# Perceiver block: where the second batch's heads are made, when two linear-attention tiles are turned, and the order of the last experts

## What was changed

GpSimd no longer makes heads: VectorE makes all of the second batch's, tiles 4 and 5 before its loop over tiles, tile 6 in the round of tile 0 and tile 7 in that of tile 1. GpSimd starts on the low parts of `w_qkv` when all heads are made. TensorE turns tiles 0 and 1 of linear attention right behind the products of tiles 6 and 7 of that stage. In the last stage the inputs of unit 15 are made before the results of unit 13, where they stood behind them, and VectorE puts the additions of unit 13 between the products of unit 15 and the low part of these. The semaphores `late_rec`, `late_heads` and `late_sums` are gone from the list of names.

```diff
@@ -339,7 +339,6 @@
         WC_FROM, WC_EVERY = 12, 8
         HEADS_FROM, HEADS_EVERY = 6, 5
-        POOL_TILES = (TT - 2, TT - 1)
@@ -530,14 +529,7 @@
-            pool.wait_ge(s["late_rec"], 1)
-            for n, t in enumerate(POOL_TILES):
-                us = slice(H, 2 * H)
-                head = heads_of(t)
-                nc.gpsimd.tensor_tensor(head, sums_of(t, slice(0, DH)), sums_of(t, slice(LOW, OC)), ALU.add).then_inc(s["late_sums"], 1)
-                pool.wait_ge(s["late_sums"], n + 1)
-                nc.gpsimd.tensor_tensor(head, head, sum_rec[:, us, t % LT:t % LT + 1].broadcast_to([P, H, DH]), ALU.mult)\
-                    .then_inc(s["late_heads"], 1)
+            pool.wait_ge(s["heads_ready"], TT)
             for part in range(3):
@@ -1250,10 +1242,10 @@
             split_heads(0)
             split_heads(1)
-            reciprocals(1).then_inc(s["late_rec"], 1)
-            dve.wait_ge(s["late_rec"], 1)
-            add_sums(LT)
-            finish_heads(LT)
+            link(reciprocals(1))
+            for t in (LT, LT + 1):
+                add_sums(t)
+                finish_heads(t)
             for t in range(TT):
@@ -1265,9 +1257,9 @@
                 else:
                     statistics(t)
-                if t == 0:
-                    add_sums(LT + 1)
-                    finish_heads(LT + 1)
+                if t < LT - 2:
+                    add_sums(LT + 2 + t)
+                    finish_heads(LT + 2 + t)
                 if t == TT - 2:
@@ -1388,10 +1380,14 @@
                 nc.vector.tensor_tensor(fft[:, i % 2], psum[:, 2 + i % 2, :], fft[:, i % 2], ALU.mult)\
                     .then_inc(s["ffn_s"], 1)
+
+            def products_low(i):
+
                 dve.wait_ge(s["ffn_s_hi"], i + 1)
                 low_part(ffs_lo[:, i % 2], fft[:, i % 2], ffs_hi[:, i % 2]).then_inc(s["ffn_s_split"], 1)
             expert_products(0)
+            products_low(0)
@@ -1424,7 +1420,11 @@
                     split_expert((i + 5) // 2)
                 expert_products(i)
-                add_experts(i - 1)
+                if i == E * B - 1:
+                    add_experts(i - 2)
+                products_low(i)
+                if i != E * B - 2:
+                    add_experts(i - 1)
             add_experts(E * B - 1)
@@ -1709,10 +1709,7 @@
             def turn_heads(t):
-                if t in POOL_TILES:
-                    pe.wait_ge(s["late_heads"], t - POOL_TILES[0] + 1)
-                else:
-                    pe.wait_ge(s["heads_ready"], t + 1)
+                pe.wait_ge(s["heads_ready"], t + 1)
                 if t >= 2:
@@ -1801,6 +1798,15 @@
                 last.then_inc(s["state_mm"], 1)
             pe.wait_ge(s["state_done"], 2 * DC)
+            def turn_linear(t):
+
+                pe.wait_ge(s["la_done"], t + 1)
+                if t >= 2:
+                    pe.wait_ge(s["la_split"], t - 1)
+                for c in range(DC):
+                    last = nc.tensor.transpose(psum[:, 4 + t % 2, c * P:(c + 1) * P], la[:, t, c * P:(c + 1) * P], ident[:])
+                last.then_inc(s["la_tp"], 1)
+
             for t in range(TT):
@@ -1809,6 +1815,8 @@
                                             start=True, stop=True)
                 last.then_inc(s["la_mm"], 1)
+                if t >= TT - 2:
+                    turn_linear(t - (TT - 2))
@@ -1824,15 +1832,10 @@
                                parts(feat_hi, feat_lo, slice(b * L, (b + 1) * L)), s["logit_rows"])
-            for t in range(TT):
-                pe.wait_ge(s["la_done"], t + 1)
-                if t >= 2:
-                    pe.wait_ge(s["la_split"], t - 1)
-                for c in range(DC):
-                    last = nc.tensor.transpose(psum[:, 4 + t % 2, c * P:(c + 1) * P], la[:, t, c * P:(c + 1) * P], ident[:])
-                last.then_inc(s["la_tp"], 1)
-                if t:
-                    project(t - 1)
+            for t in range(2, TT):
+                project(t - 2)
+                turn_linear(t)
+            project(TT - 2)
             transpose_tokens(2, 0)
@@ -1886,9 +1889,12 @@
             expert_in(1, 1)
             for i in range(2, E * B):
-                expert_out(i - 2)
+                if i < E * B - 1:
+                    expert_out(i - 2)
                 expert_in(i, 0)
                 expert_in(i, 1)
+
+            expert_out(E * B - 3)
             expert_out(E * B - 2)
```

More of the change, by code:

```diff
@@ L262, in perceiver_block @@
             max_scores max_read shift_cols shift_tp shift_ready shift_loaded shift_final xT_tp xT_copied
-            scores_ready exp_done lo_ready prob_slot_free out_slot_free whole_read whole_folded whole_slot_free heads_ready sums_done late_rec late_heads late_sums wc_moved x_back0 x_back1
+            scores_ready exp_done lo_ready prob_slot_free out_slot_free whole_read whole_folded whole_slot_free heads_ready sums_done wc_moved x_back0 x_back1
             wqkv_loaded0 wqkv_loaded1 wqkv_loaded2 wproj_loaded wc_high wc_split concat_tp concat_copied concat_split concat_mm concat_added ffnw_loaded bias_loaded
```

## What the kernel has to compute

```python
def xattn(q, c, w_q, w_kv, w_concat):            # q 2x512x512, c 2x8192x512
    qh = heads(q @ w_q)                          # 16 heads of 32
    k, v = split(c @ w_kv)
    prob = softmax(qh @ k.T / sqrt(32))
    return join_heads(prob @ v) @ w_concat
def attn(x, w_qkv, b_qkv, w_proj, b_proj):       # linear attention, 16 heads
    q, k, v = split(x @ w_qkv + b_qkv)
    q, k = elu(q) + 1, elu(k) + 1
    out = (q @ (k.T @ v)) / (q @ sum(k) + 1e-8)
    return join_heads(out) @ w_proj + b_proj
def ffn(x, gate_w, Wu, Wv, Wo):                  # 8 experts, inner width 128
    w, topi = top2_softmax(x @ gate_w)
    Y = (silu(x @ Wu) * (x @ Wv)) @ Wo           # for each expert
    return sum_of_selected(Y, topi, w)
x = x + xattn(layernorm(x), ctx, ...)
x = x + attn(layernorm(x), ...)
x = x + ffn(layernorm(x), ...)
```

## The kernel as it stood

| what | value |
|---|---|
| time, median of 3 runs | 1510.92 us (1509.41 to 1511.12) |
| profiled execution: its own time, its span | 1510.98 us, 1509.2 us |
| TensorE matmul busy | 1479.0 us (98%) |
| VectorE, ScalarE, GpSimd busy | 1336.0 us (89%), 1141.1 us (76%), 57.0 us (4%) |
| chain that ended last | PE 87%, DVE 9%, ACT 2% |
| head multiplications on VectorE (L1209, 6): shortest, median, longest | 681, 683, 4936 ns |
| granted clock, mean | 0.993 |

### One profiled run, no edit

The page is one execution under the profiler, slowest core; times in us unless marked ns, Lnnn a source line. Parts: engine busy times, 40 slices in busy tenths (PEclk is TensorE's granted clock), DMA queues, the critical chain, the costliest instruction groups (busy, mean ns, idle before and its releaser), DMA issues.

```text
span 1509.2 us, 43017 instructions
## 1 busy us (share of the span) xinstructions
PE 1479.0 (98%) x19458; PEld 1000.1 (66%) x19458; DVE 1336.0 (89%) x1069; ACT 1141.1 (76%) x1356; POOL 57.0 (4%) x56
## 2 busy tenths in 40 slices
PE   9999799999999999999999999999999989999998
PEld 6676466666666666666666666666666678877876
DVE  3857999999999999999999999999999975685655
ACT  3455699999999999999999999999999943144111
POOL 1010400000000000000000000000000050000000
PEclk9999899999999999999999999999999999999999
DMA  9848230000000000003000000000000110320001
GB/s 356 289 138 240 48 91 2 3 2 2 2 2 2 2 3 2 2 2 106 2 2 2 3 2 2 2 2 2 2 3 2 33 74 1 79 89 0 0 1 56
DMA packets 39053, 62.54 MB, mean 41 GB/s; under 512 B 3346, under 2 KB 14674, under 8 KB 38482
## 3 DMA queue, kind: packets, MB, share of 16 engines
q1 hardware_dynamic: 38868, 59.76, 12.2%
HBM read 51.27 MB, written 2.10 MB: 35 GB/s over the span
## 4 chain that ended last, share of the span: by engine, by line
PE 87%; DVE 9%; ACT 2%; issue 1%; DMA 0%; DVEq 0%; ACTq 0%
PE psum L1656 29%; PE psum L1705 28%; PE psum L1451 11%; PE psum L1674 7%; PE psum L1479 4%; PE psum L1492 3%; DVE arena L1185 3%; DVE late_parts L935 1%; PE psum L1863 1%; PE psum L1865 1%; PE psum L1864 1%; ACT arena L705 1%; ACT arena L563 1%; DVE bn L901 1%; DVE arena L1322 0%
## 5 line engine op out<-in xcount | busy, mean ns | idle before, releaser
L1185 DVE TENSOR_TENSOR arena<-arena 128x2048 bf16<-128x2048 f32 (+1 forms) x456 | 1010.3, 2286 | 9.3 <-ACT arena L705 9.0
L705 ACT ACTIVATE arena<-psum 128x1024 f32<-128x1024 f32 x1024 | 960.8, 1033 | 60.7 <-PE psum L1656 60.7
L1705 PEld LDWEIGHTS psum<-arena 128*128 128x128 bf16 x14560 | 566.4, 98 | 218.3 <-DVE arena L1185 4.2
L1656 PE MATMUL psum<-arena 98*128 98x512 f16 x2048 | 614.1, 381 | 5.0 <-ACT arena L705 3.5
L1705 PE MATMUL psum<-arena 128*128 128x65 f16 x14560 | 593.8, 194 | 0.7 <-DVE arena L1185 0.7
L1451 PE MATMUL psum<-late_parts 128*128 128x512 f32 x864 | 206.2, 394 | 6.3 <-DVE resid L1247 3.7
L1656 PEld LDWEIGHTS psum<-arena 98*128 98x128 f16 x2048 | 130.6, 98 | 108.1 <-ACT arena L705 102.1
L1451 PEld LDWEIGHTS psum<-late_parts 128*128 128x128 f32 x864 | 161.8, 189 | 41.8 <-DVE late_parts L1235 3.9
L1674 PE MATMUL psum<-arena,resid 128*33 128x512 f32 x448 | 118.8, 609 | 0.0
L951 DVE COPY arena<-psum 128x1024 f32<-128x1024 f32 x32 | 39.1, 1222 | 54.6 <-PE psum L1479 54.4
L871 ACT ACTIVATE arena<-psum 128x512 f32<-128x512 f32 x16 | 9.6, 598 | 92.1 <-PE psum L1451 92.1
(11 more groups left out here) (192 smaller groups left out, 712.5 us busy)
## 6 DMA issues: line engine op xcount, KB each, us to landing
arena<-in_ctx_dram SPq DMA_DIRECT2D x32, 1024.0 KB, 7.6
arena<-in_L_attn_w_qkv_dram SPq DMA_DIRECT2D x3, 1024.0 KB, 9.5
resid<-in_x_dram SPq DMA_DIRECT2D x4, 512.0 KB, 9.4
arena<-arena SPq DMA_DIRECT2D x8, 256.0 KB, 4.6
arena<-in_L_ffn_Wu_dram SPq DMA_DIRECT2D x8, 256.0 KB, 5.2
arena<-in_L_ffn_Wv_dram SPq DMA_DIRECT2D x8, 256.0 KB, 5.3
arena<-in_L_ffn_Wo_dram SPq DMA_DIRECT2D x2, 1024.0 KB, 8.1
out_dram<-resid SPq DMA_DIRECT2D x8, 256.0 KB, 2.1
```

The costliest lines, as they stand in the source:

```text
L705: nc.scalar.activation(place_of(g), psum[:, sl:sl + 2, :].rearrange("p a n -> p (a n)"), ACT.Exp, scale=SCALE).then_inc(s["exp_done"], 1)
L1185: nc.vector.tensor_tensor(prob_lo[:, first - 1:first - 1 + size].rearrange("p a n -> p (a n)"), both, hi, ALU.subtract).then_inc(s["lo_rea ...
L1656: last = nc.tensor.matmul(psum[:, 2 * (g % 2) + a, :], kparts[0:3 * DH + 2, first:first + P], qparts[0:3 * DH + 2, b * H + h, :], start=Tr ...
L1705: mm = nc.tensor.matmul(psum[:, 4 + n % 2, t * OC:(t + 1) * OC], lhs, v, start=first and a == 0 and t == 0 and part == 0, stop=False, skip ...
```

## Measured

Run time stayed within half a per cent, down by 0.16%.

The changed kernel takes 1508.02 us (median of 14 runs, 1506.9 to 1511.2) against 1511.01 us before (14 runs, 1509.41 to 1511.6): ratio 0.9984, 95% interval 0.9977 to 0.999. That is 3.0 us faster, where 8.9 us were forecast; 1508.02 lies above the range that ended at 1505.5.

The account below looks back on a forecast made before the run. The prediction took TensorE to bound the kernel, with three places where it waits for VectorE: −5.3 + 0.3 − 3.9 = −8.9 us, giving 1502.0 us, range 1499.5 to 1505.5.

Parts of the forecast that it names:

- the heads: Concat stage: with GpSimd waiting for all heads, the fourth concat loses its wait and slow matmuls, 3.74 + 1.55 = 5.3 us saved.
- linear attention: First projection still waits for VectorE's split of tile 0; four transposes delay the division of tile 7 a little: +0.3 us.
- the end: Last stage: unit 15's inputs start earlier, VectorE's last additions run nearly unbroken to 1502.8 against 1506.74: −3.9 us.
- the head multiplication of 4.94 us: Concat stage: VectorE's multiplication, slow while GpSimd subtracted weights, should return to 0.68 us once GpSimd waits for all heads.
- harmless once they came later: Concat stage: GpSimd's weights come later but are needed about 10 us after they are ready; no cost was added.

## Afterwards

### Why the prediction was wrong

**What the time was made of.** The prediction added −5.3 us for the heads, +0.3 for linear attention and −3.9 for the end, and came to 1502.0 us; 1508.02 us were measured, 3.0 less than the 1511.01 before. The main cause of the measured outcome is that the new order of the last stage brought its gain and the heads' part (VectorE makes all heads, GpSimd subtracts its weights after them) brought none, because VectorE's wait for GpSimd came back at another operation: TensorE lost 3.71 us of waiting and 1.56 us of slower matmuls there, as it had lost 3.74 and 1.55 before. The new order of the last stage alone took 1506.61 us, 4.3 less than the 1510.9 of the kernel before, and the heads' part alone took 1512.35 us, 1.4 more. The 5.9 us between forecast and measurement are mostly the heads' term of 5.3; another 0.8 lie outside the profiled span, for which the forecast had no term, and the end gave 0.4 more than forecast.

**The step that failed.** The prediction read the head multiplication of 4.94 us as a wait for GpSimd's weight subtraction, and that was right: with GpSimd idle it took 0.69 us. It then took the subtractions as harmless once they came later, because their results are needed some 10 us afterwards. This is the step that failed, a cost put at nothing: it asked when GpSimd's work is due, and not which VectorE operations would run beside it in its new place. Two subtractions now fill the stretch from 1219.2 to 1228.4 us, and a small step of the next layer norm, the addition of epsilon to four variances, falls into it: 4.18 us for an operation that takes 0.17 us elsewhere, ending with GpSimd. The root of the variances, the next copy of turned heads, their split and the addition to the residual stand behind it, so TensorE waited 3.71 us before the seventh concat (a tile's heads times `w_concat`) and ran its twelve matmuls in 4.56 us instead of 3.00. Before the change it had waited 3.74 us and taken 4.57 us at the fourth. The wait had not gone but moved.

**That this is the cause** is shown by moving GpSimd alone. With its second and third subtraction held back until the means and deviations are through, and nothing else changed, the kernel took 1501.80 us, 6.2 less than the changed kernel: the addition took 0.17 us and the concat behind it started without a wait and took 3.00 us. Of the 6.2 us, 5.5 lie between the first concat and the turning behind the seventh (27.52 us in the changed kernel, 22.02 here), 0.5 lie outside the span (2.63 and 2.15 us), and 0.2 weren't placed. This kernel comes to the forecast 1502.0 us within 0.2, and its trace, set against that of the kernel before, gives the terms one by one: 5.6 us less in the concat stage (forecast 5.3), 0.16 more in linear attention (0.3), 4.15 less in the end (3.9). So the sizes were right within 0.3 us each, and only the first wasn't to be had from the change as it stands. That the whole agrees to 0.2 us is partly luck: the terms give 9.6 us, 9.1 were measured, and 0.3 of the rest lie outside the span.

**How VectorE waits.** Cutting each subtraction into four pieces of 1.25 us left GpSimd as busy, but the addition took 1.32 us instead of 4.18, and the kernel 1503.70 us. So this VectorE operation waits for the GpSimd instruction that is running and then goes ahead of what GpSimd still has to do; it isn't slowed by a sharing of bandwidth, since GpSimd worked on without a break (10.02 us for eight pieces) while the addition took no more than a piece's time. The Trainium skill, page "SBUF — State Buffer", section "SBUF: two separate sides", states such a lock: the port pair that the two engines share is "an exclusive lock, not a bandwidth split", taken for the whole instruction by whichever of a GpSimd operation and a VectorE operation of certain kinds (two inputs from SBUF, against a GpSimd operation that reads SBUF, or a mode that uses both ports) starts first. The trace agrees, with 4.18 us behind a whole subtraction and 1.32 us behind a piece.

**The clock** is a part of the loss. In the four microseconds behind the wait the granted clock was 0.57 of full speed in the kernel before and in the changed one, so most of them ran at the lower of its two levels (1.2 and 2.4 GHz). The stretches are 4 us of the timeline; the columns are busy us (instructions) of PE, PEld, DVE, ACT and POOL, then the clock, the DMA share and GB/s. The kernel before:

```profile
1218.00:1222.00 4.00, 0.29 (x3) 0.06 (x2) 3.96 (x4) 2.47 (x2) 3.20 (x2) 1.00 0.00 0
1222.00:1226.00 4.00, 3.98 (x11) 3.18 (x12) 2.54 (x4) 0.00 (x0) 3.43 (x1) 0.57 0.00 0
```

The changed kernel:

```profile
1227.00:1231.00 4.00, 0.30 (x3) 0.08 (x2) 3.08 (x6) 1.48 (x3) 1.36 (x1) 1.00 0.41 131
1231.00:1235.00 4.00, 3.99 (x11) 3.15 (x12) 2.63 (x4) 4.00 (x6) 0.00 (x0) 0.57 0.00 0
```

The kernel with GpSimd held back, at the same place:

```profile
1227.00:1231.00 4.00, 4.00 (x24) 3.28 (x23) 3.10 (x6) 4.00 (x6) 4.00 (x1) 1.00 0.40 131
1231.00:1235.00 4.00, 3.94 (x23) 3.10 (x21) 3.65 (x7) 2.90 (x5) 0.38 (x1) 1.00 0.00 0
```

In this kernel, without the wait of 3.7 us, there is no drop.

**Linear attention** was forecast at +0.3 us, because earlier turning can't move a split that VectorE makes after its last division, while the transposes delay that division's input. The distance from the state products to the first projection grew from 21.54 to 21.70 us, +0.16, in the two traces, and was 21.70 again with GpSimd held back; no run tried this part alone.

**The end** was forecast at −3.9 us and gave −4.3 when it was the only change. The step was right: with unit 15's inputs moved ahead, its products are ready while TensorE still makes results, so that VectorE's last twelve additions run without a pause, and TensorE has neither the wait of 2.4 us before the last results nor the lower clock in them. In the kernel before, the granted clock was 0.50 from 1502 to 1505 us:

```profile
1501.38 0.47 PE L1863 MATMUL psum<-late_parts 128*128 128x512 f32 x1 [2.37 <-DVE resid L1377]
...
1503.54 0.63 PE L1863 MATMUL psum<-late_parts 128*128 128x512 f32 x1
```

In the changed kernel it was 1.00 from 1497 to 1500 us:

```profile
1499.34 0.39 PE L1866 MATMUL psum<-late_parts 128*128 128x512 f32 x1
```

**What stays open.** The heads' part alone came out 1.4 us slower, and the traces show no loss in the concat stage: the state products behind it start at 1308.63 us, against 1308.64 before. Of the 1.4 us, 0.8 lie outside the span: a run's own time less its span was 1.83 us (median) in the kernel before and 1.81 with the new order of the end alone, but 2.62 with the heads' part alone and 2.63 in the changed kernel. It fell to 2.15 and 2.14 in the two kernels in which only GpSimd's subtractions were held back or cut, so it goes with GpSimd's program; why wasn't tried. The other 0.6 us lie in the last stage, which the heads' part doesn't touch: from the inputs of unit 2 to those of unit 14 the trace takes 101.24 us (from 1381.47 to 1482.71) instead of 100.61 (1381.51 to 1482.12), and nearly every unit 8.42 us instead of 8.37. The changed kernel, which has the same heads' part, took 8.37 us for them in its trace, so that part by itself doesn't bring it; what makes a unit longer stays open.

### What to carry to other kernels

When work of GpSimd is moved in time, list the VectorE operations in the stretch where it lands, the four-element ones too, and ask of each whether it is of a kind that waited here (an operand in PSUM spared it, but operands in SBUF alone didn't mean a wait) and who waits behind it. A slow operation that is cured by moving its rival is only cured if the rival has somewhere to go: here holding GpSimd back until the small statistics were done (6.2 us) or shorter GpSimd instructions (4.3 us) turned a change of 3.0 us into one of 9.1 and 7.2 us. At the end of the kernel, making the last unit's inputs ahead of an earlier unit's results paid 4.3 us, since VectorE then had its last additions to make in one piece and TensorE no longer waited for them.

### What the runs showed of the hardware that was not expected

- The wait didn't go by the size of the VectorE operation: four numbers per partition (0.17 us alone) took 4.18 us beside GpSimd, as 512 had taken 4.94. Each ended close behind the GpSimd instruction, by 0.02 and 0.54 us.
- Not every VectorE operation waits. Beside a running GpSimd subtraction, one with an operand in PSUM (0.68 us), the batch-norm statistics (0.69), their aggregation (four in 0.38) and a reciprocal of four numbers (0.17) took their usual times; an operation on four numbers with two SBUF inputs took 0.75 instead of 0.16 us beside pieces of 1.25 us.
- The time outside the span rose by 0.8 us (1.83 to 2.62) with the heads' part, in the middle of the kernel, and fell by 0.5 us (2.63 to 2.15) with a change to GpSimd's program alone.
